# The routed mixture behind the focus attention: two chunks' routing moved into the attention's last iteration, expert weights copied to a fixed ring, the tiles of all chunks in one series

## The diff under test

The last focus iteration is written out body by body (`last_steps`; the first two keep their loop) and carries the routers of groups 0 to 3 and `positions` and `slots` of chunks 0 and 1, at bodies given by tables. In a body that takes part, DVE does norm, statistics, ranks and slots between `back_project` and the copy of the third value group; PE transposes the group's tokens at the body's end and computes the logits behind hp 0 of the next body, both in bank 0 of `ps_m`, so PE waits for DVE to have read the logits (`mix_rows`) or the counts (`slot_counts`) before the next `front_tokens`. POOL sends chunk 0 and half of chunk 1 from bodies 10 to 15. Logits and counts are first copied out of PSUM, which adds one DVE step per chunk.

```diff
+        STATS_AT, NORM_AT, TOKENS_AT, LOGITS_AT = {3: 0, 4: 1, 7: 2, 8: 3}, {4: 0, 5: 1, 8: 2, 9: 3}, \
+            {5: 0, 6: 1, 9: 2, 10: 3}, {6: 0, 7: 1, 10: 2, 11: 3}
+        PLACES_AT, SLOTS_AT = {8: 0, 12: 1}, {9: 0, 13: 1}
+        SEND_AT = {10: (0, 0, 2), 11: (0, 2, 4), 12: (0, 4, 6), 13: (0, 6, 8), 14: (1, 0, 2), 15: (1, 2, 4)}
...
@@ DVE, last iteration's body
+                        if final and b in LOGITS_AT:
+                            begun["ranks"] = mix_rows(NG + LOGITS_AT[b])
+                        if final and b in SLOTS_AT:
+                            begun["slots"] = slot_counts(SLOTS_AT[b])
...
                         if not first and final:
                             back_project(b - 1)
+                        if final and b in NORM_AT:
+                            g = NORM_AT[b]
+                            mix_norm(NG + g, g, "M", normed_rows(g))
+                        if final and b in STATS_AT:
+                            dve.wait_ge(sem("O_x"), STATS_AT[b] * GB + GB + 1)
+                            mix_stats(NG + STATS_AT[b], STATS_AT[b])
+                        if final and b in LOGITS_AT:
+                            mix_ranks(NG + LOGITS_AT[b], begun["ranks"])
+                        if final and b in SLOTS_AT:
+                            slots(SLOTS_AT[b], begun["slots"])
                         evacuate_group(n, 2)
...
@@ PE, a tile
-            def tile_hidden(c, i, e):
+            def tile_hidden(c, i):
...
-                mm(tile_bank(j)[:, 0:HID], xt[:, k % 2, t * P:(t + 1) * P],
-                   w1[:, bass.ds(e, 1), :].rearrange("p e f -> p (e f)"), start=True, stop=True).then_inc(sem("M_h"), 1)
-
-            def tile_turn(c, i):
-                j = c * SLOTS + i
-                pe.wait_ge(sem("E_hc"), j + 1)
+                pe.wait_ge(sem("M_acc"), past("M_acc", j + 1))
                 for f in range(NF):
-                    last = tr(tile_bank(j)[:, (NF + f) * P:(NF + f + 1) * P], h_tok[:, j % 4, f, :])
-                last.then_inc(sem("E_ht"), 1)
+                    last = mm(tile_bank(j)[:, f * P:(f + 1) * P], w_now[:, j % 4, f * P:(f + 1) * P],
+                              xt[:, k % 2, t * P:(t + 1) * P], start=True, stop=True)
+                last.then_inc(sem("M_h"), 1)
...
@@ DVE, a tile
+            def tile_weights(c, i):
+                j = c * SLOTS + i
+                if i == 0:
+                    dve.wait_ge(sem("D_slots"), c * 2 + 1)
+                e = dve.value_load(expert[c][0:1, i:i + 1], min_val=0, max_val=EXP - 1)
+                if j >= 4:
+                    dve.wait_ge(sem("M_h"), past("M_h", j - 3))
+                dve.tensor_copy(w_now[:, j % 4, :], w1[:, bass.ds(e, 1), :].rearrange("p e f -> p (e f)"))\
+                    .then_inc(sem("M_acc"), 1)
```

More of the change, by code:

```diff
@@ L896, in update, with send @@
                         .then_inc(sem("fast_bias"), 1)
+            def send(c, low=0, high=CT):
+                pool.wait_ge(sem("D_slots"), c * 2 + 2)
+                if c == 0:
+                    pool.wait_ge(sem("stored"), 16 * (NC + 3))
+                for t in range(low, high):
+                    for k in range(2):
+                        pool.indirect_dma_start(
+                            slots_in[c], bass.IndirectOffsetOnAxis(ap=slot_no[c][:, k, t:t + 1], axis=0),
+                            normed_rows(c * 2 + t // GT)[:, t % GT, :], None).then_inc(sem(f"sent_{c % 2}"), 16)
             def fast_focus():
@@ L921, in body @@
                             query_parts(ahead[0], p)
-                    fast_steps(pool, it, body)
+                        if it == MAX_ITER - 1 and b in SEND_AT:
+                            send(*SEND_AT[b])
+                    focus_steps(pool, it, body)
                     update(it * B + B - 1, B - 1, it)
@@ L934, in general_focus @@
                             maxima(n)
+                send(0)
+                send(1, 0, CT // 2)
             any_path(pool, fast_focus, general_focus)
[L938 to L946, removed]
             def fetch(c, w):
@@ L1981, in change_sum, with positions @@
                 mm(ps_m[:, bank, 0:1], ones[:, :], dtot[:, :], start=True, stop=True).then_inc(sem("d_sum"), 1)
+            def positions(c):
+                pe.wait_ge(sem("M_step"), past("M_step", c * 30 + 14))
+                w = CT * EXP
+                mm(ps_m[:, 0, 0:w], ahead_b, sel.rearrange("p t e -> p (t e)"), start=True, stop=False)
+                for t in range(CT - 1):
+                    mm(ps_m[:, 0, (t + 1) * EXP:w], ones_b[:, 0:P],
+                       sel[:, t, :].unsqueeze(1).broadcast_to([P, CT - 1 - t, EXP]), start=False, stop=t == CT - 2)
+                for t in range(CT):
+                    last = mm(ps_m[:, 0, w:w + EXP], ones_b[:, 0:P], sel[:, t, :], start=t == 0, stop=t == CT - 1)
+                last.then_inc(sem("M_lg"), 1)
             def fast_focus():
@@ L2070, in general_focus @@
                         change_sum(it, 0)
-                mix_tokens(NG)
-                mix_logits(NG, 0)
+                for c in range(2):
+                    for g in (2 * c, 2 * c + 1):
+                        mix_tokens(NG + g)
+                        mix_logits(NG + g, 1)
+                    positions(c)
             pe.wait_ge(sem("consts"), FIRST_CONSTS)
@@ L3227, in _ @@
[L3227 to L3232 removed]
+            for j in range(4):
+                tile_weights(0, j)
+            COLLECT_AT = {(1, 17): (0, 0), (1, 20): (0, 1), (2, 1): (0, 2), (2, 4): (0, 3),
+                          (2, 21): (1, 0), (3, 1): (1, 1), (3, 5): (1, 2), (3, 8): (1, 3),
+                          (3, 17): (2, 0), (3, 20): (2, 1)}
             for c in range(NC):
[L3234 removed]
```

413 lines of the change are left out of this document (209 added, 204 removed).

## The program it belongs to

```python
x = x + 0.5 * _L0_ffn_ref(_layernorm(x), ...)
x = x + _L0_attn_ref(_layernorm(x), ...)
x = x + 0.5 * _L0_ffn_ref(_layernorm(x), ...)
x = x + 0.5 * _L1_ffn_ref(_layernorm(x), ...)   # dense in this kernel
x = x + _L1_attn_ref(_layernorm(x), ...)        # "focus": 3 iterations
x = x + 0.5 * _L1_ffn_ref(_layernorm(x), ...)   # routed in this kernel

def _L1_ffn_ref(x, Wr, br, W1, b1, W2, b2):     # 8 experts, 128 -> 256 -> 128
    logits = xf @ Wr + br
    topk_w, topk_idx = jax.lax.top_k(logits, 2)
    topk_w = jax.nn.softmax(topk_w, axis=-1)
    h = relu(einsum('th,ehf->etf', xf, W1) + b1)
    y = einsum('etf,efh->eth', h, W2) + b2
    out = sum over the two chosen experts of topk_w * y
```

## Where the time went without the edit

| what | value |
|---|---|
| median of 3 runs (lowest, highest) | 1626.96 us (1626.93, 1631.5) |
| the profiled execution: time, span | 1628.88 us, 1627.1 us |
| PE, DVE, ACT, POOL busy | 83%, 59%, 54%, 34% of the span |
| mean granted clock of PE | 0.914 |

### One profiled run, no edit

One profiled execution on the slowest core, in us unless ns is written; L12 is line 12 of the kernel. 1 busy time (PEld: TensorE's weight loads), 2 busy tenths in 40 slices (PEclk: granted clock), 3 DMA queues, 4 the chain that ended last, 5 costly groups with the idle time before them and its releaser, 6 DMA issues. The chain is left out here.

```text
span 1627.1 us, 37370 instructions
## 1 busy us (share of the span) xinstructions
PE 1345.3 (83%) x11553; PEld 938.6 (58%) x11553; DVE 966.6 (59%) x3027; ACT 883.8 (54%) x1723; POOL 549.5 (34%) x846
## 2 busy tenths in 40 slices
PE   2688888888769999997899969999799995588882
PEld 2466666666547777775555545555455553466661
DVE  2477787787636767676456555666566665435112
ACT  2466666666434434342577747777566662255551
POOL 4355565555310000111233322332222220735533
PEclk9899999999769999998699989999899997699896
DMA  5322222232031000000455544455354440233432
GB/s 129 78 57 62 77 65 51 77 76 68 14 102 50 11 11 10 10 16 26 112 124 135 127 112 99 119 122 129 77 126 112 113 123 5 74 97 95 118 107 69
DMA packets 103111, 129.63 MB, mean 80 GB/s; under 512 B 10873, under 2 KB 90193, under 8 KB 93780
## 3 DMA queue, kind: packets, MB, share of 16 engines
q1 hardware_dynamic: 98900, 119.86, 29.0%
q0 software_dynamic: 4096, 8.40, 1.7%
HBM read 90.83 MB, written 37.23 MB: 79 GB/s over the span
## 5 line engine op out<-in xcount | busy, mean ns | idle before, releaser
L1267 ACT ACTIVATE e_buf<-ps_q 128x1024 f32<-128x1024 f32 x192 | 196.2, 1022 | 113.6 <-PE ps_q L1939 113.5
L1950 PE MATMUL ps_o<-e_buf,v_st 128*32 128x256 f32 x3072 | 209.6, 391 | 0.4 <-ACT e_buf L1267 0.3
L1267 ACT ACTIVATE e_buf<-ps_k 128x1024 f32<-128x1024 f32 x192 | 195.6, 1019 | 13.9 <-PE ps_k L1939 12.0
L2337 DVE TENSOR_REDUCE mx<-ps_q 128x6 f32<-128x768 f32 x128 | 121.9, 952 | 65.6 <-PE ps_q L1535 65.0
L1939 PE MATMUL ps_q<-q_st,k_st 73*128 73x256 bf16 x768 | 121.1, 282 | 29.2 <-DMA q_st<-scr_q 17.0
L2819 DVE COPY o_sb<-ps_o 128x256 f32<-128x256 f32 x192 | 81.0, 422 | 106.3 <-PE ps_o L1950 64.9
L1104 ACT ACTIVATE e_buf<-ps_k 128x768 f32<-128x768 f32 x128 | 103.2, 806 | 71.8 <-PE ps_k L1547 70.2
L773 POOL TENSOR_SCALAR_AFFINE_SELECT e_buf<-e_buf 128x512 f32<-128x512 f32 x128 | 87.6, 684 | 139.8 <-ACT e_buf L1104 123.6
L1831 PEld LDWEIGHTS ps_o<-w,e_buf 128*128 128x128 f32 x1024 | 123.0, 195 | 9.2 <-issue 8.1
L1831 PE MATMUL ps_o<-w,e_buf 128*128 128x128 f32 x1024 | 128.2, 279 | 0.0
L1939 PEld LDWEIGHTS ps_q<-q_st,k_st 73*128 73x128 bf16 x768 | 60.7, 99 | 115.8 <-issue 65.1
(11 more groups left out here) (392 smaller groups left out, 3228.4 us busy)
## 6 DMA issues: line engine op xcount, KB each, us to landing
q_st<-scr_q SPq DMA_DIRECT2D x64, 576.0 KB
k_st<-scr_k SPq DMA_DIRECT2D x192, 192.0 KB
scr_q<-parts SPq DMA_DIRECT2D x64, 192.0 KB, 2.1
scr_k<-parts SPq DMA_DIRECT2D x96, 64.0 KB
slots_in<-heads_out SPq DMA_DIRECT2D x4, 1472.0 KB
heads_out<-slots_in SPq DMA_DIRECT2D x20, 256.0 KB, 3.1
slots_out<-heads_out SPq DMA_DIRECT2D x20, 256.0 KB, 2.7
out_dram<-x SPq DMA_DIRECT2D x8, 256.0 KB
```

Source lines behind the costliest of these rows:

```text
L1267: act.activation(e_buf[g % 2][:, hp * 2 % HG:hp * 2 % HG + 2, :], (ps_q, ps_k)[hp % 2][:, :, :], ACT.Exp).then_inc(sem("fast_exp"), 1)
L1950: last = mm(ps_o[VW * j:VW * j + VW, g % 2, 0:T], v_st[p][:, kt, HG * g + j, :], e_buf[g % 2][:, j, kt * T:(kt + 1) * T], start=kt == 0, s ...
L2337: red(mx[:, hp * 2:hp * 2 + 2, :], ps_q[:, :, 0:3 * P].rearrange("p u (c k) -> p u c k", c=3), AX.X, ALU.max).then_inc(sem("row_max"), 1)
```

## Expected

PE sets the pace in the attention's last iteration, followed by a one-link-at-a-time chain, four chunks and a tail. Terms -39 + 20 - 41 = -60 took the 1627.1 span to 1567; forecast 1567 us, 8 in 10 for 1545 to 1594.

## Measured

The kernel now needs 2.2% less time.

The changed kernel takes 1594.8 us (median of 10 runs, 1582.34 to 1608.19) against 1628.2 before (10 runs, 1625.31 to 1633.4): a ratio of 0.9784 with a 95% interval of [0.9748, 0.9819]. It is faster, by about 33 us; whether by 2% is not settled, as the interval holds 0.98. The forecast was 1567 with a range to 1594: the median lies 28 above the one and 0.8 above the top of the other. One of the ten runs, 1608.19, was in a slower state, and the ratio leaves it out; the median of the other nine is 1590.91, inside the range and 24 above the forecast.

What follows compares the result with a forecast made beforehand.

Steps and rivals of the forecast that it cites:

- The gap: From the attention's last DVE step to the first hidden layer: 5.1 us in place of 44.1, so -39, between -40 and -36.
- its lower bound: Lower bound for the stretch between attention and first hidden layer: 4.0 us, DVE's exit from the branch and one weight copy.
- The last iteration: Attention's last iteration, carrying the added router work: +20 us, summed by bodies, with bounds of 6 and 31.
- the term of DVE: In the last iteration, DVE's router work delays PE only beyond measured slack, 2.0 us or 2.6 in bodies with logits.
- The series of tiles: Four chunks, first hidden layer to last quad copy: 147 us against 188.0, so -41, between -55 and -22.
- the crossings: Passing from chunk to chunk, a quad's load stands behind a store in SP's queue: 1.3 us each, 4 together.
- The tail: After the last quad copy, last store, gathers, adds and store of x: 29.8 us, the same before and after.
- (1): Rival: small hand-overs set the pace; iteration pays its upper bound, 31, tiles stay at 1.45 us; 1597 us, chance 0.09.
- (2): Rival: POOL's transfers bound the series, each held up for a whole weight copy, pitch 1.68; 1587 us, chance 0.05.
- (3): Rival: held POOL transfers lose more than the copy's length; slower beyond pitch 2.2, 1653 us at 2.5; chance 0.03.
- (4): Rival: copy not needed in time or a wait keeps chunks apart; the gap alone pays, 1608 us, chance 0.03.
- The page cited ahead: Says DVE's fp32 SBUF copies lock GpSimd out of its descriptor port; at worst POOL would need 200 us more.

Runs made afterwards that it cites:

- e8: Against the changed kernel: quad loads ahead of stores, DVE's router work in pieces, later exponentials, counts a body behind their ranks; 1552.66 us, ratio 0.9548.
- e1: Against the changed kernel: SP issues the load of quad k+3 ahead of the store of quad k, nothing else; 1573.15 us, ratio 0.9679.
- e9: Against the changed kernel: all sends of chunks 0 and 1 placed behind the attention's loop, none in its last iteration; 1603.67 us in one run.

## Looking back

### Why the forecast had the mechanism and missed the size

**The gap** (-39, measured -39.9): right to a microsecond, by the path of its lower bound, not by the one it summed. It took DVE's exit for PE's and put the first quad's transposes behind it; in the trace PE, out after 2.26, does them while DVE is still leaving (3.76), and the first hidden layer waits only for DVE's exit and one weight copy.

**The last iteration** (+20, measured +28.8): the mechanism is right, the term of DVE was too small. PE's own price of a group, put at 2.2, measures 2.16 in e8. The bodies where the forecast is far off are those behind DVE's bursts: body 8, 2.3 forecast and 5.5 measured; body 10, 5.3 and 7.0; body 11, 2.5 and 4.5; body 12, 0.9 and 2.9. Body 14 missed the other way: 2.6 forecast for the slots ahead of it, and 12.81 us measured against 12.83 before. Two things failed in the late bodies. The prices were taken where POOL did no tensor work: the norm at 1.12 takes 1.70 beside POOL's query parts, ranks at 2.86 take 3.7 (1317.19 to 1320.87), the slots at 4.57 only 4.3 to 4.75. And behind the longer waits PE's clock falls (0.81 in body 8, 0.82 in body 10), for which the sum had nothing, although the prediction named it in its last sentence. With the bursts in pieces and the counts apart, e8 leaves 12.1.

**The series of tiles** (-41, measured -14.7): the step that failed is the last one, the crossings and the loads in them. Tiles (1.25 against 1.23), weight copies (0.29 against 0.42), the two chunks with a router (41.1 and 41.0 in e1 against 41) and the plain ones (33.0 and 32.4 against 31 and 30) came near. With the loads early the whole is 147.5 against 147; that it is so close is partly luck, as the plain chunks are 4.4 longer than put and the 4 put for crossings were no longer needed. The prediction did see that a load stands behind a store in SP's queue, but charged it at the three crossings with 1.3 us each. From its own figures, 4.5 for copy, issue and landing against 4.1 of cover, comes 0.4; for the 1.3 it gave no working. Measured, PE waits 2.35, 4.22 and 3.06 us there, and 3.1 more in five places inside the chunks, which the sum had at nothing. In the changed kernel a critical load takes 3.2 to 5.0 from issue to PE's start, where the sum had the median landing, 3.1; in the kernel before, too, single loads of a quad landed only after 4.6. A quad of tiles gives 5.4 us of cover, and copy, issue and landing need as much. And the waits are followed by tiles of 2.2 us in place of 1.25 (hidden layers at 1498.43, 1500.65 and 1502.87 behind the wait at 1495.33), for which the sum had nothing either.

**The tail**: right, 30.0.

**The rivals.** (1) The time is near its 1597, and its mechanism is half there: the iteration did pay nearly its upper bound, but the tile did not stay at 1.45, so the cause in the series is another. (2) and (3) fall: POOL's pitch stayed at 0.97 + 0.30, and doubling the copies left its gathers at 952 ns. The page cited ahead, the Trainium skill's "SBUF — State Buffer", section "SBUF: two separate sides", is not borne out for copies this short; the same section says that the shared ports go to whichever engine starts first. With that the trace fits, in the other direction: DVE's copies of 0.29 us grow to at most 0.53 beside POOL's transfers, and the norms from 1.11 to 1.70 beside its tensor work; that the ports are the cause is not shown by a run. (4) falls: behind its late load chunk 1 goes on from chunk 0 with no new filling of the pipeline, and the wait at a crossing is 2.4 to 4.2 us.

**What stays open.** How much of the 28.8 is the lower clock alone was not separated. The ten runs of the changed kernel lie 26 us apart, and only one was profiled. Those of e8_counts_later lie 5 apart; those of the kernel before lie 8 apart beside the changed kernel, but 13 and 23 on the chips of other experiments, so the change need not be the cause. Part of the scatter arises ahead of it: the first `back_project` of the last iteration starts between 1178.7 and 1187.9 us in the profiles of the twelve changed kernels, which do the same work up to there. Waits after which the clock falls in one run and perhaps not in another could explain it. The Trainium skill, "TensorE: Matmul & The Clock Gate", section "What's actually happening", tells of a number of slow matmuls at a kernel's start that varies between runs of one kernel; no run here shows it for these waits.

### What to carry to other kernels

When a stage gets faster, price its prefetch anew: a load that stands behind a store in one queue has as its cover only the work between that store and the load's use, and the faster tile is what shrinks it (here 5.4 us a quad in place of 6.2, an estimate from the pitches of 1.25 and 1.45 us a tile). Issuing the load a step earlier cost a few lines here and gave 17 to 22 us, half to two thirds of what the whole change gave. Work moved into an engine's "idle" time must be priced beside the neighbours that it gets there, and be cut to the gaps that the trace shows; here bursts of up to 6 us cost more than the same work in pieces.

### What the runs showed of the hardware

- A wait of PE costs more than its length when the granted clock falls behind it: 4.22 us of waiting was followed by outputs of 1.22 us in place of 0.71, and in chunk 2 about 5 us were lost to the clock beside 6 to waiting. The length of a wait alone does not tell: one of 1.86 us in body 14 left the clock at 1.00, one of 2.60 at the same place in e9 was followed by 0.66, and one of 1.76 at 1495.33, some 9 us behind the wait of 4.22, by three outputs of 1.22.
- DVE's work from SBUF to SBUF is slower beside POOL's tensor instructions: four norms take 1.70 us beside them and 1.11 without, comparisons 0.41 and 0.69 us in place of 0.21. POOL's gathers were not slowed by DVE's copies: 955 ns in the median with one copy a tile, 952 with two.
- Loads of a quad (256 KB) landed in 3.1 us in the median of the kernel before and in 4.6 at most; the ones that PE waited for in the changed kernel took 3.2 to 5.0 from issue to use. What made single ones longer was not separated.
